# Audio tower on eight cores: the last tile's scores copied to memory, and the order of the steps around them

### Which function is being tuned?

```python
h = tok(x)                                  # mean of 4 frames, 32 position features, product with W, bias
n = layernorm(h)
q, k, v = n @ w_qkv + b_qkv                 # 16 heads of 16
scores = (q @ k.T) * hd ** -0.5             # 63 x 63 for each head
idx = top_k(scores, 6)                      # all others are masked with -1e9
h = h + softmax(masked scores) @ v @ w_out + b_out
x_int = clip(round(layernorm(h) / scale), -127, 127)
out = h + (x_int * scale) @ (ternary - 1).T + bias
```

### Which lines change?

Tile 3's scores are copied like the others (`s:3`, `s:31` in ScalarE's list; which tiles are copied is read from that list, and `max`, `cut` and `z` follow). The lists are ordered anew, with other banks. The converted integers of all tiles are written by ScalarE (`xic`) instead of VectorE (`xiT`): a Relu that leaves them 127 too high, and `ffc`, two products per tile of a constant -127 with the ternary weights, takes that off in PSUM. Two constants are new. The fillers go from 22, 18, 4, 6 to 30, 8, 4, 6.

```diff
--- before.py
+++ after.py
@@ -31,7 +31,7 @@
 F32_MAX = 3.4028234e38
 
 WARM_UP = (8,)
-FILL = (22, 18, 4, 6)
+FILL = (30, 8, 4, 6)
 
 
 
@@ -58,28 +58,28 @@
 
 ORDERS = {
     "pool": """
-        frames:0 frames:1 frames:2 frames:3 frames:31 tern:0 hb:0 h2b:0 hb:1 hb:2 hb:3 h2b:1 h2b:2 h2b:3
+        frames:0 frames:1 frames:2 frames:3 frames:31 hb:0 hb:1 hb:2 tern:0 h2b:0 hb:3 h2b:1 h2b:2 h2b:3
     """,
     "act": """
-        lv1:0 rs1:0 h:0 lsc:0 hnT:0 lv1:1 rs1:1 qk:0 qk:01 h:1 hnT:1 s:0 s:01 lv1:2 rs1:2 qk:1 qk:11 hnT:2
-        h:2 s:1 etop:0 lv1:3 s:11 rs1:3 qk:2 ln:0 h:3 qk:21 etop:1 v:0 hnT:3 s:2 pT:0 s:21 ln:1 pT:01 qk:3
-        qk:31 etop:2 v:1 v:2 oT:0 ln:2 pT:1 pT:11 v:3 etop:3 ln:3 oT:1 pT:2 pT:21 oT:2 lv2:0 rq:0 pT:3 pT:31
-        lv2:1 rq:1 oT:3 lv2:2 rq:2 lv2:3 rq:3 h2:3
+        lv1:0 rs1:0 h:0 hnT:0 lv1:1 rs1:1 qk:0 qk:01 hnT:1 h:1 s:0 lv1:2 s:01 rs1:2 qk:1 qk:11 hnT:2 lv1:3
+        etop:0 s:1 h:2 s:11 qk:2 ln:0 rs1:3 qk:21 etop:1 v:0 v:1 s:2 hnT:3 ln:1 s:21 pT:0 h:3 qk:3 qk:31
+        pT:01 pT:1 etop:2 s:3 s:31 pT:11 ln:2 oT:0 etop:3 oT:1 v:2 pT:2 ln:3 pT:21 v:3 oT:2 lsc:0 pT:3 lv2:0
+        pT:31 rq:0 lv2:1 rq:1 oT:3 lv2:2 rq:2 xic:0 lv2:3 rq:3 xic:1 h2:3 xic:2 xic:3
     """,
     "dve": """
-        frames:01 scl:0 st1:0 mv1:0 hn:0 frames:11 st1:1 mv1:1 hn:1 frames:21 st1:2 mv1:2 max:0 hn:2 max:01
-        st1:3 ztop:0 mv1:3 cut:0 max:1 den:0 hn:3 max:11 shift:0 ztop:1 z:0 den:1 z:01 cut:1 max:2 max:21
-        shift:1 ztop:2 z:1 z:11 den:2 cut:2 max:3 max:31 shift:2 ztop:3 z:2 den:3 z:21 h2:0 shift:3 cut:3
-        st2:0 z:3 z:31 mv2:0 h2:1 st2:1 mv2:1 qf:0 xi:0 h2:2 qf:1 st2:2 mv2:2 xi:1 xiT:0 qf:2 st2:3 xi:2
-        mv2:3 y:0 xiT:1 qf:3 xi:3 xiT:2 y:1 xiT:3 y:2 y:3
+        frames:01 st1:0 mv1:0 frames:11 hn:0 st1:1 mv1:1 hn:1 frames:21 scl:0 st1:2 mv1:2 max:0 hn:2 max:01
+        st1:3 mv1:3 ztop:0 cut:0 den:0 max:1 max:11 shift:0 ztop:1 z:0 hn:3 z:01 den:1 cut:1 shift:1 z:1
+        max:2 z:11 max:21 ztop:2 cut:2 den:2 max:3 max:31 shift:2 ztop:3 z:2 z:21 den:3 cut:3 shift:3 h2:0
+        z:3 z:31 st2:0 mv2:0 h2:1 st2:1 mv2:1 h2:2 qf:0 qf:1 xi:0 st2:2 mv2:2 xi:1 st2:3 mv2:3 qf:2 xi:2
+        qf:3 xi:3 y:0 y:1 y:2 y:3
     """,
     "pe": """
-        warm:0@6 fill:0@6 tokp:0@7 tok:0@7 tok:01@7 fill:1@6 tokp:1@3 tokp:2@0 tokp:3@2 tok:1@3 fill:2@6
-        hnT:0@5 fill:3@6 tok:11@3 qk:0@1 qk:01@4 hnT:1@1<qk:0 tok:2@0 s:0@4 tok:21@0 qk:1@3 qk:11@7<s:0
-        tok:3@2 tok:31@2 hnT:2@1 s:1@3 qk:2@7 qk:21@1 v:0@0<tok:2 v:1@7<qk:2 hnT:3@6 s:2@1 pT:0@5
-        pT:01@0<v:0 qk:3@6 qk:31@4<s:2 v:2@1 pv:0@0 s:3@2 pT:1@7<v:1 pT:11@1<v:2 v:3@6 proj:0@1<pT:11 pv:1@7
-        pT:2@0 pT:21@6 proj:1@1<proj:0 pv:2@0 pT:3@6 pT:31@2 proj:2@0 pv:3@6 res:3@5 xiT:0@4 proj:3@5
-        xiT:1@2 ff:0@6 xiT:2@7 ff:1@2 xiT:3@6 ff:2@4 ff:3@1
+        warm:0@5 fill:0@5 tokp:0@0 tok:0@0 tok:01@0 fill:1@5 tokp:1@7 tokp:2@2 tok:1@7 fill:2@5 tok:11@7
+        hnT:0@6 fill:3@5 tokp:3@0<tok:0 qk:0@4 qk:01@5 hnT:1@1 tok:2@2 tok:21@2 s:0@3 qk:1@1 qk:11@7<tok:1
+        tok:3@0 tok:31@0 hnT:2@1<qk:1 s:1@3 qk:2@1 qk:21@7 v:0@5<s:1 v:1@6 s:2@1 pT:0@7 hnT:3@5<v:0
+        pT:01@6<v:1 qk:3@5 qk:31@3<s:2 pT:1@7<pT:0 v:2@5<qk:3 s:3@1 pv:0@0 pT:11@7<pT:1 v:3@2<s:3 pv:1@4
+        proj:0@1 pT:2@6 pT:21@3 proj:1@5<v:2 pv:2@7 pT:3@1 pT:31@0 proj:2@3 pv:3@7 res:3@6 ffc:0@0 proj:3@6
+        xiT:0@3 ffc:1@4 ffc:2@2 xiT:1@5 ff:0@0 ffc:3@3 xiT:2@1 ff:1@4 xiT:3@5 ff:2@2 ff:3@3
     """,
 }
 
@@ -125,6 +125,8 @@
         minus_big = sb("minus_big", [P, P], BF16)
         act_max = sb("act_max", [P, 1])
         minus_round = sb("minus_round", [P, 1])
+        minus_least = sb("minus_least", [P, 1])
+        minus_act_max = sb("minus_act_max", [P, P], BF16)
         ident = cst[:, C_ID:C_ID + P]
         inv_count, inv_count2 = cst[:, C_INV:C_INV + 1], cst[:, C_INV2:C_INV2 + 1]
         log_inv_count = cst[:, C_LNINV:C_LNINV + 1]
@@ -279,6 +281,7 @@
 
 
         copied = sorted({t for name, t, _, _, _ in order(ORDERS["act"]) if name == "s"})
+        raised = {t for name, t, _, _, _ in order(ORDERS["pe"]) if name == "ffc"}
         summed = {t for name, t, _, _, _ in order(ORDERS["pe"]) if name == "res"}
 
         def copies_to(t, i):
@@ -337,6 +340,8 @@
             nc.gpsimd.memset(eps[:, :], EPS).then_inc(small_done, 1)
             nc.gpsimd.memset(act_max[:, :], ACT_MAX).then_inc(small_done, 1)
             nc.gpsimd.memset(minus_round[:, :], -ROUND - ACT_MAX).then_inc(small_done, 1)
+            nc.gpsimd.memset(minus_least[:, :], ACT_MAX - ROUND).then_inc(small_done, 1)
+            nc.gpsimd.memset(minus_act_max[:, :], -ACT_MAX).then_inc(small_done, 1)
             nc.gpsimd.memset(v[:, :, :, :, :, :], 0.0).then_inc(v_cleared, 1)
 
             def frames(t, c):
@@ -372,7 +377,7 @@
                     nc.scalar.activation(bk_par[:, c, par:par + 1], k_bias[:, c:c + 1], ACT.Copy,
                                          scale=cst[:, C_EVEN + par:C_EVEN + par + 1]).then_inc(bk_par_done, 1)
             nc.scalar.activation(minus_big[:, :], ident, ACT.Copy, scale=-BIG).then_inc(minus_big_done, 1)
-            act.wait_ge(small_done, 3)
+            act.wait_ge(small_done, 4)
             act.wait_ge(bk_par_done, 2 * CH)
 
             def tokens(t, i):
@@ -482,7 +487,13 @@
                 nc.scalar.activation(xiT[:, t, :, :], chunks_in_psum("xiT", t), ACT.Identity, bias=minus_round[:, :])\
                     .then_inc(xiT_done[t], 1)
 
-            steps = {"h": tokens, "h2": attended, "qfa": scaled, "xia": integers, "lv1": log_variance_1, "rs1": rstd_1, "hnT": copy_hnT, "qk": bias_qk, "v": copy_v, "s": copy_s,
+            def integers_up(t, i):
+
+                act.wait_ge(xiT_ps, t + 1)
+                nc.scalar.activation(xiT[:, t, :, :], chunks_in_psum("xiT", t), ACT.Relu, bias=minus_least[:, :])\
+                    .then_inc(xiT_done[t], 1)
+
+            steps = {"xic": integers_up, "h": tokens, "h2": attended, "qfa": scaled, "xia": integers, "lv1": log_variance_1, "rs1": rstd_1, "hnT": copy_hnT, "qk": bias_qk, "v": copy_v, "s": copy_s,
                      "etop": exp_top, "ln": log_den, "pT": exp_pT, "oT": copy_oT, "lsc": log_scale,
                      "lv2": log_variance_2, "rq": quant_scale}
             for name, t, i, _, _ in order(ORDERS["act"]):
@@ -752,18 +763,25 @@
                     last = nc.tensor.transpose(chunks_in_psum("xiT", t)[:, c, :], xi[:, t, c * P:(c + 1) * P], ident)
                 last.then_inc(xiT_ps, 1)
 
+            def feed_forward_shift(t, i):
+
+                until(small_done, 5)
+                until(ternT_done, 1)
+                for c in range(CH):
+                    nc.tensor.matmul(in_psum("ff", t)[:, 0:D], minus_act_max[:, :], ternT[:, c, :], start=(c == 0), stop=False)
+
             def feed_forward(t, i):
 
                 until(ternT_done, 1)
                 until(xiT_done[t], 1)
                 for c in range(CH):
                     last = nc.tensor.matmul(in_psum("ff", t)[:, 0:D], xiT[:, t, c, :], ternT[:, c, :],
-                                            start=(c == 0), stop=(c == CH - 1))
+                                            start=(c == 0 and t not in raised), stop=(c == CH - 1))
                 last.then_inc(ff_ps, 1)
 
             steps = {"warm": keep_busy, "fill": fill, "tokp": position_products, "tok": token_products, "res": residual, "hnT": transpose_hn,
                      "qk": queries_keys, "v": values, "s": scores, "pT": transpose_z, "pv": weigh_v, "proj": project,
-                     "xiT": transpose_xi, "ff": feed_forward}
+                     "xiT": transpose_xi, "ffc": feed_forward_shift, "ff": feed_forward}
             for name, t, i, _, before in order(ORDERS["pe"]):
                 for other in before:
                     wait_read(other)
```

### Where does the old version spend its time?

One profiled execution on the slowest core, in us unless ns is written; L12 is line 12 of the kernel. 1 busy time (PEld: TensorE's weight loads), 2 busy tenths in 40 slices (PEclk: granted clock), 3 DMA queues, 4 the chain that ended last, 5 costly groups with the idle time before them and its releaser, 6 DMA issues.

```text
span 53.3 us, 1492 instructions; the slowest of 8 cores (50.6 to 53.3 us)
## 1 busy us (share of the span) xinstructions
PE 45.3 (85%) x572; PEld 34.6 (65%) x572; DVE 35.3 (66%) x140; ACT 31.9 (60%) x94; POOL 15.6 (29%) x27
## 2 busy tenths in 40 slices
PE   4999259999996799959999999999999999964600
PEld 2339128786895489739987997888697877722100
DVE  1006030337045309999999999999999987799830
ACT  4500043054209988998999999997786697533000
POOL 5936008055890690000000000000039753201400
PEclk9999995579999999999999999999999999999995
DMA  0689999999993100000000000000000000002052
GB/s 0 161 269 59 317 328 334 312 314 320 315 183 118 46 0 0 0 0 0 18 0 6 0 0 0 0 12 0 0 0 12 0 0 0 0 0 98 12 191 93
DMA packets 2930, 4.69 MB, mean 88 GB/s; under 512 B 331, under 2 KB 1004, under 8 KB 2924
## 3 DMA queue, kind: packets, MB, share of 16 engines
q1 hardware_dynamic: 2924, 4.61, 30.7%
HBM read 4.08 MB, written 0.52 MB: 86 GB/s over the span
## 4 chain that ended last, share of the span: by engine, by line
PE 57%; DVE 12%; ACT 11%; DMA 10%; issue 2%; SPq 2%; DVEq 0%
DMA pos<-in_w_pos 10%; PE ps L716 8%; PE ps L688 7%; PE ps L676 7%; PE ps L660 7%; PE ps L745 5%; ACT k L426 5%; PE ps L700 5%; PE ps L640 4%; PE ps L655 4%; PE ps L718 3%; PE ps L729 3%; DVE y L610 3%; DVE qf L592 2%; DVE xiT L604 2%
## 5 line engine op out<-in xcount | busy, mean ns | idle before, releaser
L354 POOL TENSOR_TENSOR h2b<-h,bias_rows 128x256 f32<-128x256 f32 x4 | 3.0, 750 | 24.9 <-DVE h L574 21.4
L676 PE MATMUL ps<-hnT,wqk 128*128 128x128 f32 x64 | 8.0, 277 | 0.0
L676 PEld LDWEIGHTS ps<-hnT,wqk 128*128 128x128 f32 x64 | 7.6, 192 | 0.3 <-issue 0.2
L426 ACT ACTIVATE k<-ps,bk_par,cst 128x128 f32<-128x128 f32 x16 | 6.5, 467 | 0.0
L534 DVE MAX8 top<-s 128x8 f32<-128x63 f32 x48 | 6.5, 208 | 0.0
L716 PE MATMUL ps<-cst,z 128*128 128x128 f32 x32 | 6.1, 285 | 0.0
L514 DVE BATCH_NORM_STATS2 st<-ps 128x6 f32<-128x256 f32 x4 | 1.7, 426 | 6.1 <-PE ps L660 6.1
L660 PE MATMUL ps<-wtok,xsT 128*128 128x256 f32 x16 | 5.7, 469 | 0.0
L718 PE MATMUL ps<-minus_big,cut 128*128 128x128 bf16 x32 | 5.7, 219 | 0.0
L273 POOL TENSOR_TENSOR X<-X 128x256 f32<-128x256 f32 x5 | 3.6, 725 | 6.6 <-DMA X<-in_x 6.6
L716 PEld LDWEIGHTS ps<-cst,z 128*128 128x128 f32 x32 | 4.5, 140 | 0.9 <-issue 0.2
(11 more groups left out here) (70 smaller groups left out, 88.3 us busy)
## 6 DMA issues: line engine op xcount, KB each, us to landing
X<-in_x SPq DMA_DIRECT2D x8, 256.0 KB, 6.0
wqk<-in_w_qk SPq DMA_DIRECT2D x2, 256.0 KB, 6.2
out<-y SPq DMA_DIRECT2D x4, 128.0 KB, 1.7
wtok<-in_w_tok SPq DMA_DIRECT2D x1, 256.0 KB, 5.4
wv<-in_w_v SPq DMA_DIRECT2D x1, 256.0 KB, 7.5
wo<-in_w_out SPq DMA_DIRECT2D x1, 256.0 KB, 8.7
tern_i<-in_w_ffn SPq DMA_DIRECT2D x1, 256.0 KB, 8.8
bias_rows<-in_b_rows SPq DMA_DIRECT2D x1, 256.0 KB, 8.9
```

The costliest lines, as they stand in the source:

```text
L426: last = nc.scalar.activation(k[:, t, c, :, par, :], qk[:, 1, :].rearrange("p (b n) -> p b n", b=2), ACT.Identity, bias=bk_par[:, c, par:p ...
L676: last = nc.tensor.matmul(chunks_in_psum("qk", t, c)[:, o, :], wqk[:, c, ci, o, :], hnT[:, t, ci, :], start=(ci == 0), stop=(ci == CH - 1))
```

### How fast was the old version?

| what | value |
|---|---|
| time, median of 3 runs (range) | 54.73 us (54.44 to 54.89) |
| the profiled execution: its time, its span on the slowest core | 55.07 us, 53.3 us |
| spans of the 8 cores | 50.6 to 53.3 us |
| busy: PE, DVE, ACT, POOL | 45.3, 35.3, 31.9, 15.6 us |
| chain that ended last: PE, DVE, ACT, DMA | 57%, 12%, 11%, 10% of the span |
| idle DVE before its first statistics of a tile (L514) | 6.1 us |

### Did it help?

New time over old: 0.961, so faster.

The kernel after takes 52.66 us (52.47 to 52.74, 4 runs) beside 54.81 us (54.44 to 55.03, 4 runs) of the kernel before: a ratio of 0.961, 95% interval 0.955 to 0.967, 2.15 us less. 53.8 us had been forecast; 52.66 us lies under the range.

The account below looks back on a forecast made before the run. It took TensorE, VectorE and ScalarE to be almost fully busy from 24 to 38 us, with the last tile's chain through TensorE, then VectorE, after. 54.73 - 0.6 (order, net of copies) - 0.3 (tail) = 53.8 us, range 52.8 to 54.9.

Parts of the forecast that it names:

- The gain should come from the order that the free banks allow: Ahead of the dense stretch: the second tile's last token product moves earlier on TensorE; minus 0.6 us net of ScalarE's copies.
- Second tile's statistics moved up by 0.8 us, its scores by 1.0 us: Before the dense stretch: statistics, at 15.10 us, start 0.8 us sooner; scores, at 23.32 us, about 1.0 us sooner.
- ScalarE's copies take back 0.4 us: Dense stretch: two added score copies on ScalarE, 1.2 us together, return 0.4 us of the earlier start.
- the 0.6 us that were forecast: Second tile's scores about 1.0 us sooner, less 0.4 us for ScalarE's copies: minus 0.6 us.
- the rival that ScalarE sets the pace: Dense stretch: ScalarE, not TensorE, sets it; copies delay the last tile's scores, 55.3 us; slower by over 1% given 0.14.
- The tail, minus 0.3 us: Last second statistics to last y's end: four conversions leave VectorE, 4.37 us becomes about 4.1 us, minus 0.3 us.

### Why the prediction missed

The main cause of the gain is the fillers (TensorE products that nothing reads), and the prediction had no term for them. The kernel before with only the first two groups of fillers changed (22 and 18 to 30 and 8) took 53.11 us beside 55.33 and 55.47 us of the kernel before on the same chip, a ratio of 0.959 (two executions of before, no interval) where the full change has 0.961 (0.955 to 0.967). The two ratios were taken beside different executions of the kernel before, so the split of the gain is read from the stages of the timelines. On the slowest cores (53.3 and 50.7 us) it is: 1.57 us the clock, 0.59 us fillers fewer ahead of the second tile, 0.08 and 0.48 us order and banks up to the first and the second tile's scores, 0.06 us the dense stretch from there to the last tile's second statistics, 0.28 us earlier position features (chance of the execution), less 0.02 us at the tail and 0.44 us at the output: 2.60 us.

- **"The gain should come from the order that the free banks allow": the step that failed.** It put the whole gain ahead of the dense stretch down to the order, 0.6 us, and left out the fillers, whose counts stand in the diff. They gave 0.59 us by their own time and 1.57 us by the clock, 2.16 of 2.60 us; order and banks gave 0.56. The start of the second tile's statistics, 15.10 us, was taken for the order's doing, but that core's clock had fallen to 0.50 between 9 and 11 us: the profile's page shows the fall, and the timeline an idle TensorE for 1.56 us between the last filler and the position products. On a core of the same execution at full clock these statistics began at 13.26 us. A fallen core ends 1.56 us late, and the time is that of the slowest of eight cores. By their spans, cores fell this way (53.1 to 54.1 us) in 11 of the 14 executions of the kernel before that ran beside the experiments, and two of the other three had a core at 57.9 or 58.3 us; no core took over 51.9 us in the 16 executions of kernels with 30 and 8 fillers. With 30 and 18, one fell in two of five, so the first group does not rule it out alone. In the profiles, a wait of 1.25 us or more ahead of the position products came on 11 of 24 cores with 22 fillers and on 4 of 40 with 30; five and one of them fell, and none after a shorter wait. So the longer group shortens the wait; that this alone makes the falls rarer was not tested.
- In stretches of 2 us from 7 us on, the fallen core's granted clock reads 0.70, 0.50 and 0.94. The Trainium skill (TensorE: Matmul & The Clock Gate, Part 1) says that the clock gate has two states, half and full, and takes no value between; the trace agrees if 0.70 and 0.94 are means of stretches in which it changed. The same page of the Trainium skill (Loop structure matters more than you think) names a long wait for a DMA ahead of a matmul as what sends TensorE cold, with 8 us in its example; here 1.56 us came before a fall, while a core that waited 2.12 us kept 1.00. The length of the wait does not decide alone.
- **Second tile's statistics moved up by 0.8 us, its scores by 1.0 us: the size came out by luck.** With 30 and 8 fillers in both, the statistics begin 5.67 us after the position products in the old order and 4.66 in the new: 1.01 us by the order. (The last token product now stands ahead of six fillers, not of four as the prediction had it.) The second tile's scores gained less than was said, 0.08 us up to the first scores and 0.48 us from there, 0.56 us instead of 1.0. That cores at full clock have them 1.15 us sooner after the position products is owed to 0.59 us of fillers, shown by that change alone. Of the 0.48 us the banks are one part: with three steps moved and the old banks, the product for the second tile's keys waited 0.43 us for ScalarE's copy of the first scores, and nothing was won.
- **ScalarE's copies take back 0.4 us: they took nothing.** The dense stretch has 23.30 us after and 23.36 before. So the order's net, 0.56 and 0.06 us, came to the 0.6 us that were forecast by two misses that cancel. The copies are not free: put alone into ScalarE's old list they lengthened that stretch by 1.19 us, so the rival that ScalarE sets the pace was true of that kernel. In the kernel after the copy stands right behind the third tile's small exponential, ahead of the oT copies and of the third tile's values, and VectorE goes from its mark of the third tile (31.16 us) to the last maxima (32.54 us) without waiting.
- **The tail, minus 0.3 us: missed.** From the last second statistics to the last y's end are 4.39 us after, 4.37 before. VectorE lost its four conversions, but ScalarE took them into a queue with log, exponential and the last h2 copy: the last two conversions run behind that copy, and VectorE waits 0.23 us for the product that follows. The queue changed the engine; what each part costs was not tested by itself.
- **The output had no term.** All four y now come in 2.1 us; their transfers are issued within 1.99 us instead of 3.58, and take 2.3 us from issue to landing instead of 1.7. From the last y's end to the span's end are 2.56 us in the mean of eight cores, 2.22 before: 0.34 us given back. The three profiles of the new order have 2.35 to 2.56 us there, those of the old order 2.14 to 2.24. That it comes of the transfers' standing closer was not tested.

### What carries over to other kernels?

When the time is that of the slowest core, look at where the cores differ before pricing a change on one of them: cut each core's timeline at the same marks, and a stage that is longer on some cores with a lower granted clock is a cost of its own. Read constants in a diff as work: fillers ahead of a DMA wait made falls of the clock rarer here (2 of 40 cores instead of 22 of 112), and ten fillers ahead of ready work were paid in full (0.59 us). A copy that pays for free banks has to be placed in its engine's queue so that the next engine never waits for it; alone it cost all its length here (1.19 us).

### What did the runs show of the hardware?

- The clock fell to 0.50 in the profiled executions after waits of 1.25, 1.30, 1.33, 1.38, 1.40 and 1.56 us for the position features, and stayed at 1.00 after waits of 1.33, 1.39, 1.40, 1.44, 1.47, 1.51, 1.56, 1.93 and 2.12 us. Each of the six falls cost the same: 11.24 to 11.26 us instead of 9.68 to 9.71 from the position products to the first scores.
- Spans of 56.2 to 58.7 us at a mean clock of 0.86 to 0.89 came up on single cores of the kernel before, one or two in each of 9 of the 14 executions beside the experiments; other kernels with 22 fillers showed 56.7 to 59.4 us in 3 of 9, and none of the 21 executions of kernels with 30 did. Where these cores lost their time was not profiled and stays open.
